# Sparse expert layers in blocks of 128 slots, with all expert weights resident in SBUF

### Which function is being tuned?

```python
def _L2_xattn_ref(x, context, Wg, bg, W1, b1, W2, b2):      # W1 (8,128,512), W2 (8,512,128)
    logits = jnp.einsum('bsd,de->bse', context, Wg) + bg
    scores_topk, idx_topk = jax.lax.top_k(logits, 2)
    weights = jax.nn.softmax(scores_topk, axis=-1)
    combine = jnp.sum(jax.nn.one_hot(idx_topk, 8) * weights[..., None], axis=-2)
    h = jax.nn.relu(jnp.einsum('bsd,edf->bsef', x, W1) + b1)
    y = jnp.einsum('bsef,efd->bsed', h, W2) + b2
    return jnp.einsum('bsed,bse->bsd', y, combine)

def _L2_ffn_ref(x, w_router, w_gate, w_up, w_down):         # w_gate, w_up (8,352,128)
    probs = jax.nn.softmax(jnp.einsum('th,eh->te', xf, w_router), axis=-1)
    topw, topi = jax.lax.top_k(probs, 2)                    # topw then divided by its sum
    combine = ...                                           # (tokens, 8)
    gate = jax.nn.silu(jnp.einsum('th,eih->eti', xf, w_gate))
    up = jnp.einsum('th,eih->eti', xf, w_up)
    down = jnp.einsum('eti,ehi->eth', gate * up, w_down)
    return jnp.einsum('eth,te->th', down, combine)

x = ... + _L1_ffn_ref(...)                                  # 16 experts, computed densely
x = x + _L2_xattn_ref(_layernorm(x), ctx, ...)              # called E2 in the kernel
x = x + _L2_ffn_ref(_layernorm(x), ...)                     # called E3
x = x + _L3_xattn_ref(_layernorm(x), ctx, ctx, ...)         # A3
x = x + _L3_ffn_ref(_layernorm(x), ...)                     # Q3
```

### Which lines change?

Tiles become blocks of 128 slots, 39 in place of 23, with one fetch and one send of 128 rows each. The fp32r parts go away: the first products are plain fp32 products of 128 x 128 x 128. All eight experts' weights of both layers stay in SBUF. Those of E2 are loaded while the dense layer E1 ends, its last-product weights into the space of the L1 attention's weights. Those of E3 are turned inside the loop of E2, one third of an expert in each of blocks 2 to 25, and ScalarE copies them straight into their place in SBUF. Per block an engine reads the expert's number into a register and copies that expert's first weights into a small double buffer (VectorE in E2, ScalarE in E3); the second product reads the resident weights at the address in TensorE's register. SyncE has no loads of E2's weights and no stores of turned weights any more. The output is stored in four parts, each when its group of tokens is done.

```diff
-TILE = 2 * P
+TILE = P
 NTILE = 2 * TOK // TILE + 7
-NB = 2 * NTILE
+NB = NTILE + 1
...
+        before_last, after_last = spec.get("loads_beside", (lambda sp: None,) * 2)
+        over_experts(sp, one, lambda: before_last(sp))
+        after_last(sp)
...
+class TurnedWeights:
+    def __init__(self, sh, sb, E, C):
+        self.first, self.last = sb("E3_first", [P, E, 2 * C * P]), sb("E3_last", [P, E, C, D])
+        self.E, self.C = E, C
+        self.zeroed = sh.counted_semaphore("E3_raw_zeroed", 1)
+        self.raw_here = [sh.counted_semaphore(f"routed_raw_here{k}", 80 * (E // 2)) for k in range(2)]
+        self.in_psum, self.ready = sh.counted_semaphore("routed_w_turned_in_psum", 3 * E), sh.counted_semaphore("routed_w_turned", 3 * E)
+    def begin(self, raw, src, bank, ident):
+        self.raw, self.src, self.bank, self.ident = raw, src, bank, ident
+    def zero(self, pool):
+        pool.memset(self.raw[:, :, :, :].rearrange("p a k f -> p (a k f)"), 0.0).then_inc(self.zeroed.sem, 1)
+    def load(self, sp, e):
+        p, raw = e % 2, self.raw
+        if e == 0:
+            sp.wait_ge(*self.zeroed(1))
+        if e >= 2:
+            sp.wait_ge(*self.in_psum(3 * e - 3))
+        for k in range(2):
+            src = self.src[k][e]
+            sp.dma_start(raw[:, p, k, 0:2 * P].rearrange("p (c h) -> p c h", h=P),
+                         src[0:2 * P, :].rearrange("(c p) h -> p c h", p=P)).then_inc(self.raw_here[p].sem, 16)
+            sp.dma_start(raw[0:96, p, k, 2 * P:3 * P], src[2 * P:352, :]).then_inc(self.raw_here[p].sem, 16)
+        sp.dma_start(raw[:, p, 2, 0:352], self.src[2][e]).then_inc(self.raw_here[p].sem, 16)
+    def turn(self, pe, q):
+        e, k = q // 3, q % 3
+        pe.wait_ge(*self.raw_here[e % 2](80 * (e // 2 + 1)))
+        if q >= 1:
+            pe.wait_ge(*self.ready(q))
+        for c in range(self.C):
+            tr = pe.transpose(self.bank[:, c * P:(c + 1) * P], self.raw[:, e % 2, k, c * P:(c + 1) * P], self.ident)
+        tr.then_inc(self.in_psum.sem, 1)
+    def keep(self, act, q):
+        e, k = q // 3, q % 3
+        n = self.C * P
+        dst = self.last[:, e, :, :].rearrange("p c d -> p (c d)") if k == 2 else self.first[:, e, k * n:(k + 1) * n]
+        act.wait_ge(*self.in_psum(q + 1))
+        act.activation(dst, self.bank[:, 0:n], ACT.Copy).then_inc(self.ready.sem, 1)
...
-        stage = sb("stage", [P, 2, 3 * 3 * P])
-        xg = sb("rows", [P, 4, 2, D])
-        XH, XL = (sb(name, [P, 2, TILE], F32R) for name in ("XH", "XL"))
-        WH, WL = (sb(name, [P, 2, F], F32R) for name in ("WH", "WL"))
-        w1, w2 = spec["rings"] if "rings" in spec else (sb("w1", [P, 3, F]), sb("w2", [P, 4, C, D]))
-        h = sb("h", [P, 2, C, TILE])
+        xg, XT = sb("rows", [P, 4, D]), sb("XT", [P, 2, TILE])
+        h, y = sb("h", [P, 2, C, TILE]), sb("y", [P, 3, D])
+        WE = sb("weights", [P, 2, W1.shape[2]])
         if gated:
-            sg = sb("sg", [P, 2, TILE])
-        y = sb("y", [P, 3, 2, D])
-        back = sb("back", [P, 2, NT, D])
+            sg = sb("sg", [P, 2, C, TILE])
+        if turns:
+            turns.begin(sb("raw", [P, 2, 3, 3 * P]), spec["turn_from"], m.banks[5], m.ident[:, :])
...
+    def turned_at(n):
+
+        return n - 2 if turns and 0 <= n - 2 < 3 * turns.E else None
...
         m.begin(sp, start)
-        if gated:
-            sp.wait_ge(*disp.expert_ready(1))
-            for i in range(3):
-                load_weights(i)
-        for i in range(3, NTILE):
-            load_weights(i)
-        if follower:
-            follower.rest(sp)
+        if turns:
+            for e in range(turns.E):
+                turns.load(sp, e)
...
     def tensor(pe):
         if spec.get("late"):
             spec["late"].tensor(pe)
-        if tag in m.turned_after:
-            m.turned_after[tag].early_tensor(pe)
         if gated:
-            turn_weights(pe, 4)
-            turn_weights(pe, 5)
             for g in range(NG):
                 norm.turn(pe, g)
                 pe.wait_ge(*norm.xnT_ready(g + 1))
                 disp.logit_products(pe, J1, m.XNT, spec["wr"], g)
             disp.rank_products(pe, J1)
-            turn_weights(pe, 6)
-            turn_weights(pe, 7)
             for j in range(NCH):
                 disp.table_products(pe, J1, j)
             pe.wait_ge(*disp.owner_ready(1))
-            pe.wait_ge(*w_turned(3 * E))
         m.begin(pe, start)
+        pe.wait_ge(*disp.expert_ready(1))
+        pe.wait_ge(*spec["weights_here"])
...
         def turn(i):
-            pe.wait_ge(*x_here[i % 4](32 * (i // 4 + 1)))
+            pe.wait_ge(*x_here[i % 4](16 * (i // 4 + 1)))
             if i >= 2:
-                pe.wait_ge(*x_split(i - 1))
-            for b in range(2):
-                tr = pe.transpose(m.banks[i % 2][:, b * P:(b + 1) * P], xg[:, i % 4, b, :], m.ident[:, :])
-            tr.then_inc(xT_ps.sem, 1)
-
-        def product(out, p, k):
-            ws = slice(k * P, (k + 1) * P)
-            pe.matmul(out, WH[:, p, ws], XH[:, p, :], start=True, stop=False)
-            pe.matmul(out, WH[:, p, ws], XL[:, p, :], start=False, stop=False)
-            return pe.matmul(out, WL[:, p, ws], XH[:, p, :], start=False, stop=True)
+                pe.wait_ge(*xT_ready(i - 1))
+            pe.transpose(T[i % 2][:, 0:P], xg[:, i % 4, :], m.ident[:, :]).then_inc(xT_ps.sem, 1)
+
+        def products(out, p, k0):
+            for c in range(C):
+                mm = pe.matmul(out[:, c * P:(c + 1) * P], WE[:, p, (k0 + c) * P:(k0 + c + 1) * P], XT[:, p, :],
+                               start=True, stop=True)
+            mm.then_inc(a_ps.sem, 1)
 
         def first(i):
             p = i % 2
-            pe.wait_ge(*x_split(i + 1))
-            pe.wait_ge(*w_split(i + 1))
-            for c in range(C):
-                k = C * i + c
-                if k >= 4:
-                    pe.wait_ge(*h_ready(k - 3))
-                bank = ring[k % 4]
-                mm = product(bank[:, 0:TILE], p, c)
-                if gated:
-                    mm = product(bank[:, TILE:2 * TILE], p, C + c)
-                mm.then_inc(a_ps.sem, 1)
+            pe.wait_ge(*xT_ready(i + 1))
+            pe.wait_ge(*w_ready(i + 1))
+            if gated:
+                if i >= 2:
+                    pe.wait_ge(*h_ready(i - 1))
+                products(m.banks[2 + p], p, 0)
+                products(m.banks[4 + p], p, C)
+            else:
+                if i >= 3:
+                    pe.wait_ge(*h_ready(i - 2))
+                products(m.banks[2 + i % 3], p, 0)
 
         def second(i):
             p = i % 2
-            pe.wait_ge(*h_ready(C * (i + 1)))
-            pe.wait_ge(*w2_here[i % 4](16 * (i // 4 + 1)))
+            e = pe.value_load(disp.expert[0:1, i:i + 1], min_val=0, max_val=E - 1)
+            pe.wait_ge(*h_ready(i + 1))
             if i >= 2:
                 pe.wait_ge(*y_out(i - 1))
             for c in range(C):
-                for b in range(2):
-                    mm = pe.matmul(Y[p][:, b * P:(b + 1) * P], h[:, p, c, b * P:(b + 1) * P], w2[:, i % 4, c, :],
-                                   start=(c == 0 and b == 0), stop=(c == C - 1), skip_group_check=True)
+                mm = pe.matmul(Y[p][:, 0:P], h[:, p, c, :],
+                               W2[:, bass.ds(e, 1), c, :].rearrange("p o d -> p (o d)"),
+                               start=c == 0, stop=c == C - 1)
             mm.then_inc(y_ps.sem, 1)
 
         turn(0)
@@ -1885,6 +1815,8 @@
                 turn(i + 1)
             if i >= 1:
                 second(i - 1)
+            if turned_at(i) is not None:
+                turns.turn(pe, turned_at(i))
...
         m.begin(act, start)
         act.wait_ge(*disp.expert_ready(1))
 
-        def weights_high(i):
-            act.wait_ge(*w1_here[i % 3](16 * (i // 3 + 1)))
+        def rows_turned(i):
+            act.wait_ge(*xT_ps(i + 1))
             if i >= 2:
-                act.wait_ge(*a_ps(C * (i - 1)))
-            act.activation(WH[:, i % 2, :], w1[:, i % 3, :], ACT.Copy).then_inc(wh_ready.sem, 1)
-
-        def rows_high(i):
+                act.wait_ge(*a_ps(2 * i - 2))
+            act.activation(XT[:, i % 2, :], T[i % 2][:, 0:P], ACT.Copy).then_inc(xT_ready.sem, 1)
+
+        def weights(i):
+            e = act.value_load(disp.expert[0:1, i:i + 1], min_val=0, max_val=E - 1)
+            if i >= 2:
+                act.wait_ge(*a_ps(2 * i - 2))
+            act.activation(WE[:, i % 2, :], W1[:, bass.ds(e, 1), :].rearrange("p o f -> p (o f)"), ACT.Copy).then_inc(w_ready.sem, 1)
+
+        def silu(i):
             p = i % 2
-            act.wait_ge(*xT_ps(i + 1))
-            act.activation(XH[:, p, :], m.banks[p][:, 0:TILE], ACT.Copy).then_inc(xh_ready.sem, 1)
+            act.wait_ge(*a_ps(2 * i + 1))
+            if i >= 2:
+                act.wait_ge(*h_ready(i - 1))
```

(164 more changed lines are left out.)

106 lines of the change are left out of this document (25 added, 81 removed).

### What did one profiled run look like?

How to read it: one execution, slowest core, us unless ns; L and a number is a source line. 1 busy time by engine, 2 the same in 40 slices (tenths; PEclk the granted TensorE clock), 3 DMA queues, 4 the chain that set the end, 5 groups by cost and what they waited for, 6 DMA issues and landing times.

```text
span 1087.3 us, 23564 instructions
## 1 busy us (share of the span) xinstructions
PE 814.2 (75%) x8079; PEld 678.4 (62%) x8079; DVE 679.8 (63%) x1653; ACT 472.3 (43%) x928; POOL 411.8 (38%) x498
## 2 busy tenths in 40 slices
PE   6998889999996899975766655567866199968105
PEld 4776777888885799764766544467766156643005
DVE  3886667777776777671332236544544669977794
ACT  4874525554552444334443431233333046634753
POOL 5663321110101611114767531367765256610710
PEclk9998789999999799996988885588888569967557
DMA  6200000000000000065444563435453200000001
GB/s 194 69 0 2 1 1 3 2 2 0 0 2 1 6 20 19 19 182 156 123 137 124 117 186 98 150 110 148 131 128 100 80 2 2 0 1 1 0 0 39
DMA packets 77120, 64.02 MB, mean 59 GB/s; under 512 B 9649, under 2 KB 66546, under 8 KB 77042
## 3 DMA queue, kind: packets, MB, share of 16 engines
q1 hardware_dynamic: 70428, 50.60, 16.0%
q0 software_dynamic: 5888, 12.07, 4.5%
q10 hardware_dynamic: 726, 0.33, 0.1%
HBM read 49.08 MB, written 13.89 MB: 58 GB/s over the span
## 4 chain that ended last, share of the span: by engine, by line
PE 57%; DVE 16%; issue 7%; another core or an unknown queue 6%; ACT 5%; DMA 4%; SPq 2%; POOL 1%; DVEq 1%; ACTq 1%; POOLq 0%
PE psum L1140 6%; PE psum L1877 3%; PE psum L738 3%; PE psum L643 3%; PE psum L680 3%; PE psum L1851 3%; PE psum L1853 3%; PE psum L658 3%; PE psum L373 2%; PE psum L347 2%; PE psum L317 2%; PE psum L2142 2%; PE psum L1852 2%; DVE X L2049 2%
## 5 line engine op out<-in xcount | busy, mean ns | idle before, releaser
L1851 PE MATMUL psum<-E_XH,E_WH 128*128 128x256 f32 x230 | 77.6, 338 | 76.0 <-DVE E_XL L2001 56.5
L1970 POOL DMA_INDIRECT y_scratch<-E_y,route_place_of x92 | 99.9, 1086 | 71.2 <-DVE E_y L2023 25.5
L1960 POOL DMA_INDIRECT E_rows<-rows_scratch,route_token_of x92 | 95.2, 1035 | 64.3 <-DVE route_token_of L1614 30.1
L1851 PEld LDWEIGHTS psum<-E_XH,E_WH 128*128 128x128 f32 x230 | 51.2, 223 | 82.8 <-DVE E_XL L2001 59.7
L1397 DVE SCALAR_TENSOR_TENSOR X<-psum,E_gates,X 128x128 f32<-128x128 f32 x256 | 71.8, 344 | 26.3 <-PE psum L1140 25.9
L1877 PE MATMUL psum<-E_w,E_h 128*128 128x128 f32 x644 | 83.6, 282 | 1.9 <-issue 1.7
L1877 PEld LDWEIGHTS psum<-E_w,E_h 128*128 128x128 f32 x644 | 79.7, 200 | 2.9 <-issue 2.7
L493 POOL TENSOR_TENSOR A_kexp<-A_kT,hmask 128x512 f32<-128x512 f32 x64 | 66.4, 1058 | 31.8 <-ACT A_kT L414 31.8
L1140 PEld LDWEIGHTS psum<-E_w,E_h 128*128 128x128 f32 x512 | 67.8, 194 | 11.5 <-ACT E_h L1226 6.0
L1852 PE MATMUL psum<-E_XL,E_WH 128*128 128x256 f32 x230 | 72.5, 315 | 0.0
L1853 PE MATMUL psum<-E_XH,E_WL 128*128 128x256 f32 x230 | 72.4, 315 | 0.0
(11 more groups left out here) (321 smaller groups left out, 2188.6 us busy)
## 6 DMA issues: line engine op xcount, KB each, us to landing
E_w<-in_L_xattn_W SPq DMA_DIRECT2D x46, 256.0 KB
E_w<-w_scratch SPq DMA_DIRECT2D x23, 384.0 KB
E_w<-w_scratch SPq DMA_DIRECT2D x23, 192.0 KB
E_back<-y_scratch SPq DMA_DIRECT2D x16, 256.0 KB, 4.8
w_scratch<-E_stage SPq DMA_DIRECT2D x8, 384.0 KB, 3.3
rows_scratch<-xn SPq DMA_DIRECT2D x8, 256.0 KB, 2.6
E_w<-in_L_ffn_routed_w SPq DMA_DIRECT2D x28, 64.0 KB, 1.8
w_scratch<-E_stage SPq DMA_DIRECT2D x8, 192.0 KB, 3.5
```

Source lines behind the costliest of these rows:

```text
L1851: pe.matmul(out, WH[:, p, ws], XH[:, p, :], start=True, stop=False)
L1960: pool.indirect_dma_start(out=xg[:, i % 4, b, :], out_offset=None, in_=rows[:, :], in_offset=bass.IndirectOffsetOnAxis(ap=disp.token_of[:, ...
L1970: pool.indirect_dma_start(out=yrows[:, :], in_=y[:, i % 3, b, :], in_offset=None, out_offset=bass.IndirectOffsetOnAxis(ap=disp.place_of[:, ...
```

### How fast was the old version?

| what | value |
|---|---|
| time, median of 3 | 1088.06 us |
| the profiled execution's own time | 1089.09 us |
| its span in the trace | 1087.3 us |
| TensorE matmul busy | 814.2 us (75%) |
| VectorE busy | 679.8 us (63%) |
| ScalarE busy | 472.3 us (43%) |
| GpSimd busy | 411.8 us (38%), 99.9 and 95.2 of it in sending and fetching rows |
| mean granted TensorE clock | 0.847 |
| read from HBM, written | 49.08 MB, 13.89 MB |
| chain of waits: TensorE, VectorE, "issue", another core or unknown queue | 57%, 16%, 7%, 6% |

### Faster or slower?

The kernel now needs 3.9% less time.

The changed kernel takes 1043.77 us, the median of 10 runs (1041.06 to 1053.14), against 1087.23 us (1078.99 to 1095.41, 10 runs). The ratio is 0.9611, with a 95% interval of 0.9575 to 0.9647: faster, by about 43 us.

What follows compares the result with a forecast made beforehand. It took TensorE's products (2.2 to 2.4 us a block) and GpSimd's row transfers (2.5 us) as floors; 17, 40 and 4 us off made 61 us, less 8 us given back: 1035 us, range 1003 to 1068 us.

Steps and rivals of the forecast that it cites:

- The two loops, 40 us less: Loops of E2 and E3: 39 blocks at 2.9 and 2.95 us against some 132 and 136 us for 23 tiles.
- the turn of a third of E3's weights at 0.7 us: Inside E2's loop: turning these weights adds 0.7 us of TensorE work in each of 24 blocks.
- waits for split rows, weights and stalled instructions: Loops before: what fills a tile's 5.5 us in E2 beyond some 3.8 us of TensorE products.
- GpSimd as the other floor: Loops after: two row transfers a block, each 0.96 us plus 0.30 us, set 2.5 us a block, 98 us per layer.
- The start of E2, 17 us less: Ahead of E2: without weight loads and stores in SyncE's queue, row stores follow the normalisation, 17 us less.
- 8 us given back for the 2 MB load in E1 and the longer stream: Stalls at the 2 MB load during E1 and at the longer instruction stream cost 8 us.
- 4 us for the output in parts and the space before E3: Output stored in four parts and lighter space before E3: 4 us less together.
- The strongest other side: Both loops: register reads and instruction stalls hold blocks at 3.9 us, 152 us per loop, 1103 us; slower had chance 0.05.

### Why the time came out inside the range, with a wrong reading at E2's start

The main cause of the gain is that the slot tables of the two sparse layers became shorter. The table is cut for the worst case, 4096 pairs plus up to seven started tiles: 23 x 256 = 5888 slots with tiles of 256, 39 x 128 = 4992 with blocks of 128. The loops are unrolled for the whole table, and tiles without tokens cost no less than the others: 6.2 us of loop for each tile taken away, 3.9 us for each block added. The kernel before with nothing altered but a table of 20 tiles of 256 took 1045.99 us, a ratio of 0.9613, where the whole change has 0.9611; the changed kernel with a table of 45 blocks took 1093.49 us, a ratio of 1.0025. Per 256 slots the two loops cost 6.5 us before and 6.6 us after. With these inputs the experts' tokens fill only 19 and 20 tiles of 256, so 20 tiles leave nothing out here; a routing that is less even could need more.

That the cost per slot stayed is the sum of two things that cancel. From the first fetch to the first result and from the last result to the read back, the two loops together took 52.4 us before and take 28.4 us now; between first and last result, 256 slots took 5.6 us before (247.2 us in 44 steps) and take 6.1 us now (230.0 us in 76 steps of 128). In the changed kernel with 45 blocks the ends took 28.7 us and 256 slots 6.3 us, and nothing was left of the gain. Which part of the change shortened the ends no run separates; the kernel before with 20 tiles, or without most of its weight loads, kept them at 52 us.

Point by point:

- **The two loops, 40 us less: right in size, in part by luck.** The forecast took 2.9 us a block in E2 and 2.95 us in E3, times 39, 113 and 115 us, against 132 and 136 us. Measured from first to last result were 3.05 and 3.01 us a block, and the whole loops lost 18.6 and 22.6 us, 41.2 us together. But 132 and 136 us are not 23 tiles at the 5.5 and 5.7 us that it read (127 and 131 us), nor the whole loops (148.3 and 151.3 us), and nothing is said of where they come from. By the spacing of the results alone the gain is 17.2 us; the other 24.0 us lie in the ends of the loops, which the forecast doesn't name. One term was too large, the turn of a third of E3's weights at 0.7 us: three transposes take 0.33 us up to the next product.

- **What the loops' gain was put down to: not said rightly.** The forecast multiplied by 39, so it contained the shorter table without naming it, and spoke of waits for split rows, weights and stalled instructions. Per slot nothing was gained. The forecast priced TensorE's work for a tile of E2 at 3.8 us and called the rest of the 5.5 us waits for data, weights and instructions. Leaving out the weight loads from the kernel before, with 23 tiles kept, gave 0.4% (ratio 0.9959, 0.9919 to 0.9998). What the resident weights and the missing split parts may save between results is used up. Plain fp32 products, which cost TensorE more per slot, are the likely reason, argued from the traces and not run by themselves. These two lines of the chain of waits in the changed kernel's E2 show four last products of a block and, below, four first ones (eight records each):

```profile
551.62 0.89 PE psum L1806 x8
552.84 0.99 PE psum L1781 x8
```

  At 0.89 us for four, an fp32 product with 128 columns takes 0.22 us, so 256 slots cost 0.45 us for 128 hidden columns; three fp32r products with 256 columns, at 0.12 us each in the profile before, cost 0.35 us. Over both loops TensorE is busy 19.6 ns per slot after and 17.1 ns before (195.7 us / 9984, 201.7 us / 11776); of the 19.6 ns, 0.8 ns are turns of E3's weights, which stood outside the loops before. That plain fp32 costs more per column agrees with the Trainium skill, page "FP8 and Floating Point Precision", section "TensorE Precision Notes", which says that true fp32 goes through the array in four passes: here 1.74 ns against 0.46 ns per column, 3.8 to 1. How the saved waits and this added work split between them was not measured by itself.

- **GpSimd as the other floor: read for the kernel after, and not held against the kernel before.** The forecast gave GpSimd 2.5 us a block, two row transfers. A tile before has four of them, one behind the other:

```profile
557.15 1.00 POOL L1970 DMA_INDIRECT y_scratch<-E_y,route_place_of  x1 [0.30 <-issue]
558.45 0.99 POOL L1970 DMA_INDIRECT y_scratch<-E_y,route_place_of  x1 [0.30 <-issue]
559.74 0.99 POOL L1960 DMA_INDIRECT E_rows<-rows_scratch,route_token_of  x1 [0.30 <-issue]
561.03 0.96 POOL L1960 DMA_INDIRECT E_rows<-rows_scratch,route_token_of  x1 [0.30 <-issue]
```

  At the medians, 0.97 and 0.99 us with 0.30 us before each, that is 5.1 us a tile, against 5.5 and 5.7 us between results over the whole of E2 and E3, and 6.0 and 6.2 us while fetches still go on. Two windows of E2 in the kernel before (columns as in the windows above) are the stretch from the first fetch to the end of the last one, and the stretch from there to the last result, when GpSimd only sends:

```profile
495.13:616.88 121.75, 77.98 (x556) 73.51 (x556) 36.04 (x66) 49.91 (x115) 83.11 (x80) 0.85 0.46 126
616.88:637.00 20.12, 18.29 (x142) 17.86 (x142) 6.68 (x16) 10.57 (x26) 9.53 (x11) 0.88 0.52 140
```

  In the first GpSimd transfers for 83 of 122 us and spends 22 us more in the gaps of 0.30 us: 86% of the time, and 88% in E3. TensorE is busy for 64% of it. In the second TensorE is busy for 91%, and results come every 3.5 us (3.75 us in E3), near the 3.8 us that the forecast had worked out for TensorE. In the changed kernel the same shares of GpSimd are 78% and 75%, and after the last fetch a result comes every 1.8 us in both layers. So the row transfers, which go with the slots and not with formats or weight loads, account for most of a tile's time before; this fits the missing weight loads having changed next to nothing. It is read from the traces; no run took transfers away or made them faster.

- **The start of E2, 17 us less: wrong, 1.3 us.** This step failed. The forecast took 466.8 us, where the chain of waits leaves TensorE, for the end of the dense layer E1, and the SyncE instructions after it for the delay. At 466.8 us the chain only passes from TensorE to SyncE's queue, which had waited for the products of the fourteenth of E1's sixteen experts; two more followed, and TensorE's last products for E1 end at 479.7 us. The timeline of the kernel before shows them, the last expert's first and last combination on VectorE, and the last normalised rows:

```profile
478.61 1.13 PE L1140 MATMUL psum<-E_w,E_h 128*128 128x128 f32 x8 [0.70 <-DVE X L1397]
...
474.77 1.13 DVE L1397 SCALAR_TENSOR_TENSOR X<-psum,E_gates,X 128x128 f32<-128x128 f32 x4 [0.46 <-PE psum L1140]
...
484.49 1.12 DVE L1397 SCALAR_TENSOR_TENSOR X<-psum,E_gates,X 128x128 f32<-128x128 f32 x4
...
487.04 2.35 DVE L206 TENSOR_SCALAR xn<-X,meanvar,rstd 128x128 f32<-128x128 f32 x8
```

  The last normalised rows were ready at 489.4 us, and SyncE had issued the last store at 491.0 us. Its queue was busy all the while but nearly in time, and the most that could be won from it was 1.6 us. In the changed kernel VectorE ends the same work at 490.35 us, 1.0 us later, and the last store, which now follows at once, takes 2.5 us where it took 3.2:

```profile
486.52 3.83 DVE L206 TENSOR_SCALAR xn<-X,meanvar,rstd 128x128 f32<-128x128 f32 x8
```

- **8 us given back for the 2 MB load in E1 and the longer stream: not shown.** GpSimd's waits for the weights of E1's last two experts are 13.5 and 5.4 us before and 11.2 and 7.5 us after, the same in sum; and VectorE began to combine the last expert at 474.77 us before and at 474.26 us after. This false cost covered half of the false gain at the start.

- **4 us for the output in parts and the space before E3: 2.8 us, all of it from the output.** From VectorE's last addition to the end of the span it is 5.5 us before and 2.7 us after. Chain of waits, before:

```profile
1081.08 0.69 DVE X L2321
```

  and after:

```profile
1039.49 0.69 DVE X L2257
```

  The space before E3 kept its length (50.8 and 51.0 us): the turns of weights that stood in it were beside VectorE's routing, which sets it.

- **The strongest other side, a block of 3.9 us from register reads and stalls: didn't happen.** In front of VectorE's copy of the weights in E2, which follows such a read, the waits for nothing visible are 0.6 us at the longest, and the blocks took 3.05 and 3.01 us. The reads are not free: in E2 the two on VectorE stand in the chain of waits with 8% of the 115.7 us, some 9 us.

The sum was 53 us, the trace shows 44.4 us. Nearly all of the difference is the start (15.7 us too much) less the 8 us given back. That the forecast of 1035 us came within 9 us of the 1043.8 us is thus partly luck: a gain that wasn't there stood against a cost that wasn't there, and the loops' gain was right as a whole while its parts were not.

### What carries over to other kernels?

Where a loop is unrolled for a worst-case table, count its padded slots first: 4096 pairs in tiles of 256 for eight experts are 5888 slots, in blocks of 128 4992. The old kernel with its table cut to 5120 slots and nothing else altered gained the same 4% as the whole change. A change that alters the tile along with formats and buffers needs a run of the old kernel with only the table's length altered; it is one line and shows what the rest is worth. And where a chain of waits passes from one engine to another, look at what the first engine does next before the gap is called removable. A floor worked out for the kernel after (here GpSimd's row transfers) belongs beside the kernel before too: there it came to 5.1 us of the 5.5 to 5.7 us that a tile took. And the ends of a loop, where the first tile fills the engines and the last one empties them, are worth a line of their own in the sum: here they were 24 of 41 us.

### What did the runs show of the hardware that was not expected?

- ScalarE's long waits without a named releaser in the kernel before didn't change with the load on the DMA engines: 38.1 us before the hidden activations of E2 with a DMA share of 0.46, 37.8 us with 0.22. The Trainium skill, page "Runtime: NRT & Kernel Launch", section "Instruction fetch mechanics", says that instructions come in blocks of 16 KiB through a queue of the sequencer and that this is mostly hidden; one instruction queue in the page of the profile before agrees on the size (46 packets, 0.75 MB, 16.3 KB each), the other doesn't (32 packets, 0.26 MB, 8 KB each). Whether these waits are such fetches, and that they are mostly hidden, no run here shows.
- The same 23 loads per loop cost nothing that mattered where the kernel before had them (removing them gave 0.4%), and cost 0.7% of the time, 13.3 us of the loops in the trace, where the changed kernel got them back.
- The granted TensorE clock in the loops rose from 0.86 and 0.83 to 0.93 and 0.90 with the change, while TensorE was busy for 68% of the loop of E2 before (100.2 of 148.3 us) and 75% after (97.9 of 129.7 us), and was 0.84 and 0.83 in the kernel before with 20 tiles, busy for 71% (91.9 of 129.4 us).
- One indirect transfer of 128 rows holds GpSimd for 0.97 us (fetch) or 0.99 us (send), with 0.30 us before the next, 1.3 us in all. While fetches and sends alternate, results come every 6.0 to 6.2 us with tiles of 256 and every 3.2 us with blocks of 128; after the last fetch, every 3.5 to 3.75 us and every 1.8 us.
